# Variance plus epsilon and negated mean of each layernorm group made on VectorE instead of GpSimd

## What was changed

The instructions that make `var_eps` and `neg_mean` leave `row_scales` on GpSimd and are issued by VectorE at the end of `row_moments`, behind a wait for the group's own aggregates. They count on a new semaphore `row_var`, for which GpSimd waits before the power. The semaphore `row_scale` now counts the power alone. The order of everything else stays.

```diff
             def row_scales(n, g):
-                mv, size = moments[n], SIZES[g]
-                pool.wait_ge(moment[n], FIRST[g + 1])
-                nc.gpsimd.tensor_scalar(var_eps[n][:, rows(g)], mv[:, rows(g), 1], XN ** -2, EPS * XN ** -2,
-                                        ALU.mult, ALU.add).then_inc(row_scale[n], 1)
-                nc.gpsimd.tensor_scalar(neg_mean[n][:, rows(g)], mv[:, rows(g), 0], -1.0, 0.0,
-                                        ALU.mult, ALU.add).then_inc(row_scale[n], 1)
-                pool.wait_ge(row_scale[n], 3 * g + 2)
+                size = SIZES[g]
+                pool.wait_ge(row_var[n], 2 * g + 2)
                 nc.gpsimd.tensor_tensor(rstd[n][:, rows(g)], var_eps[n][:, rows(g)], minus_half[:, 0:size],
                                         ALU.pow).then_inc(row_scale[n], 1)
 
             def row_shift(n, g):
-                pool.wait_ge(row_scale[n], 3 * g + 3)
+                pool.wait_ge(row_scale[n], g + 1)
...
                 if t == 0:
-                    pool.wait_ge(row_scale[n], 3 * g + 3)
+                    pool.wait_ge(row_scale[n], g + 1)
...
                 dve.wait_ge(stat[n], FIRST[g + 1])
                 for at in range(FIRST[g], FIRST[g + 1]):
                     nc.vector.bn_aggr(moments[n][:, at, :], stats[n][:, at, :]).then_inc(moment[n], 1)
+                mv = moments[n]
+                dve.wait_ge(moment[n], FIRST[g + 1])
+                nc.vector.tensor_scalar(var_eps[n][:, rows(g)], mv[:, rows(g), 1], XN ** -2, EPS * XN ** -2,
+                                        ALU.mult, ALU.add).then_inc(row_var[n], 1)
+                nc.vector.tensor_scalar(neg_mean[n][:, rows(g)], mv[:, rows(g), 0], -1.0, None,
+                                        ALU.mult).then_inc(row_var[n], 1)
```

More of the change, by code:

```diff
@@ L200, in macaron_kernel @@
             "r_tanh", "i_tanh", "decayed", "squared", "one_minus_square", "rooted"))
-        stat, moment, row_scale, normed, squared_up = ({n: sem(f"{what}{n}") for n in (1, 2, 3)} for what in (
-            "stat", "moment", "row_scale", "normed", "squares_transposed"))
+        stat, moment, row_var, row_scale, normed, squared_up = ({n: sem(f"{what}{n}") for n in (1, 2, 3)} for what in (
+            "stat", "moment", "row_var", "row_scale", "normed", "squares_transposed"))
         tree1, tree3, leaf1_lo, leaf3_lo = map(sem, ("tree1", "tree3", "leaf1_lo", "leaf3_lo"))
```

## What the kernel has to compute

```python
def _layernorm(x, axis=-1, eps=1e-05):
    m = jnp.mean(x, axis=axis, keepdims=True)
    v = jnp.var(x, axis=axis, keepdims=True)
    return (x - m) / jnp.sqrt(v + eps)

# ffn(x):  q = x Wq^T; gate = sigmoid(q routers^T); leaf_prob = product of the gates on each path
#          of a tree 8 levels deep; (leaf_prob leaf_values) Wout^T + b
# attn(x): r = sigmoid(x Wa + ba); i = sigmoid(x Wx + bx); at = sigmoid(Lam) * exp(-r log 8)
#          y[t] = at*y[t-1] + sqrt(1 - at*at) * (i * x)
x = x + 0.5 * ffn(layernorm(x))
x = x + attn(layernorm(x))
x = x + 0.5 * ffn(layernorm(x))
```

## Where the time went without the edit

| | |
|---|---|
| time, median of 3 runs | 249.37 us (248.64 to 249.8) |
| profiled execution, its own time | 248.05 us |
| its span on the slowest core | 246.2 us |
| busy: PE / DVE / ACT / POOL | 223.5 / 195.1 / 167.7 / 92.5 us |
| instructions: DVE / POOL | 477 / 127 |
| chain that ended last | PE 63%, DVE 21%, ACT 6%, issue 4%, DMA 4%, POOL 1% |
| POOL var_eps, line 365 | 15 instructions, 3.7 us busy |
| POOL neg_mean, line 367 | 15 instructions, 3.2 us busy |
| POOL rstd, line 370 | 15 instructions, 13.4 us busy |

### Profiler output for the unedited kernel

How to read it: one execution, slowest core, us unless ns; L and a number is a source line. 1 busy time by engine, 2 the same in 40 slices (tenths; PEclk the granted TensorE clock), 3 DMA queues, 4 the chain that set the end, 5 groups by cost and what they waited for, 6 DMA issues and landing times.

```text
span 246.2 us, 3981 instructions; the slowest of 8 cores (243.8 to 246.2 us)
## 1 busy us (share of the span) xinstructions
PE 223.5 (91%) x1366; PEld 144.8 (59%) x1366; DVE 195.1 (79%) x477; ACT 167.7 (68%) x275; POOL 92.5 (38%) x127
## 2 busy tenths in 40 slices
PE   4399997799999999999998999999999998697894
PEld 4285483686578444765444674445857775376651
DVE  3025888897998995874999999989798999873874
ACT  2503127497596958986975679997799997864620
POOL 1061009549143076506634242858033072063400
PEclk9999999799999999999999999999999999899999
DMA  6999960000004380051030343610504220022106
GB/s 111 240 282 335 330 240 0 0 3 0 1 3 62 109 172 3 0 123 50 0 85 1 89 67 104 129 44 6 167 0 80 94 85 1 3 85 85 72 16 256
DMA packets 10821, 21.75 MB, mean 88 GB/s; under 512 B 1073, under 2 KB 2609, under 8 KB 10546
## 3 DMA queue, kind: packets, MB, share of 16 engines
q1 hardware_dynamic: 10656, 21.50, 31.8%
q10 hardware_dynamic: 146, 0.01, 0.0%
HBM read 9.44 MB, written 4.19 MB: 55 GB/s over the span
## 4 chain that ended last, share of the span: by engine, by line
PE 63%; DVE 21%; ACT 6%; issue 4%; DMA 4%; POOL 1%; SPq 0%; DVEq 0%; ACTq 0%; POOLq 0%
PE psum L1383 32%; PE psum L1389 16%; PE psum L1334 4%; DMA norm<-in_w_q 4%; DVE state L953 4%; DVE stats L847 4%; PE psum L1485 3%; PE psum L1477 2%; PE psum L1439 2%; PE psum L1365 2%; DVE state L946 2%; DVE resid L857 2%; ACT norm L550 1%; ACT gate L532 1%; DVE prob L892 1%
## 5 line engine op out<-in xcount | busy, mean ns | idle before, releaser
L847 DVE BATCH_NORM_STATS2 stats<-resid 128x6 f32<-128x512 f32 x48 | 31.1, 676 | 5.3 <-DMA resid<-in_x 5.2
L550 ACT ACTIVATE norm<-resid,shift,rstd 128x512 f32<-128x512 f32 x32 | 28.2, 930 | 8.7 <-POOL shift L375 8.6
L365 POOL TENSOR_SCALAR var_eps<-moments 128x4 f32<-128x4 f32 (+1 forms) x15 | 3.7, 248 | 70.9 <-DVE moments L852 70.5
L402 POOL TENSOR_TENSOR n2l<-cols,n2h 128x512 f16<-128x512 f32 (+1 forms) x20 | 20.1, 1030 | 25.2 <-ACT n2h L558 21.9
L1383 PE MATMUL psum<-n2h,wxl 128*128 128x512 f16 (+1 forms) x80 | 25.8, 337 | 0.0
L1383 PE MATMUL psum<-n2h,wxh 128*128 128x512 f16 (+1 forms) x80 | 25.8, 336 | 0.0
L1383 PE MATMUL psum<-n2h,wah 128*128 128x512 f16 (+1 forms) x80 | 25.5, 337 | 0.3 <-ACT n2h L486 0.3
L1383 PE MATMUL psum<-n2h,wal 128*128 128x512 f16 (+1 forms) x80 | 25.4, 336 | 0.0
L492 ACT ACTIVATE tanh_r<-psum,columns_s,scales 128x512 f32<-128x512 f32 (+1 forms) x20 | 13.6, 687 | 13.0 <-PE psum L1389 12.9
L402 POOL TENSOR_TENSOR n3l<-norm,n3h 128x512 f16<-128x512 f32 (+1 forms) x12 | 15.3, 1302 | 17.6 <-ACT n3h L558 17.6
L953 DVE TENSOR_TENSOR_SCAN state<-decay,carry,state 128x512 f32<-128x512 f32 (+1 forms) x16 | 19.8, 1260 | 0.1
(11 more groups left out here) (149 smaller groups left out, 578.0 us busy)
## 6 DMA issues: line engine op xcount, KB each, us to landing
out_x<-resid SPq DMA_DIRECT2D x7, 512.0 KB, 2.9
resid<-in_x SPq DMA_DIRECT2D x3, 1024.0 KB, 18.1
cols<-squares_b SPq DMA_DIRECT2D x12, 256.0 KB, 4.5
norm<-squares SPq DMA_DIRECT2D x12, 256.0 KB, 4.7
norm<-in_w_q SPq DMA_DIRECT2D x2, 512.0 KB, 10.3
resid<-in_x SPq DMA_DIRECT2D x2, 512.0 KB, 14.4
norm<-in_w_out SPq DMA_DIRECT2D x2, 512.0 KB, 12.5
state<-in_w_x SPq DMA_DIRECT2D x1, 1024.0 KB, 20.2
```

Of the source, the lines that this page charges most:

```text
L402: nc.gpsimd.tensor_tensor(split_view(nl[n][:, k, :], g), by_token(columns_of(n, g), g, k), split_view(nh[n][:, k, :], g), ALU.subtract).th ...
L550: nc.scalar.activation(to, of, ACT.Identity, bias=shift[n][:, at:at + 1], scale=rstd[n][:, at:at + 1]).then_inc(normed[n], 1)
L847: nc.vector.bn_stats(stats[n][:, at, :], resid[:, at, :]).then_inc(stat[n], 1)
```

## Timing with the edit

The kernel now needs 0.71% more time.

The changed kernel takes 251.05 us (median of 20 runs, 249.44 to 270.53) against 249.46 us for the kernel before in the same series; the ratio is 1.0071 with a 95% interval from 1.0049 to 1.0093, so the change costs about 1.8 us.

What follows compares the result with a forecast made beforehand. It took PE, busy for 91% of the span, as the main engine of the path. DVE delays of 1.0 us, less 0.3 us and perhaps one other late gain, gave about +0.5 us: 249.9 us, range 248.4 to 251.4.

Steps and rivals of the forecast that it cites:

- DVE is held up by 0.26 us per group: On DVE behind each group's aggregates: the next instruction starts at about 70.57 us instead of 70.31, 0.26 us later.
- rstd starts 0.3 us earlier: On POOL (GpSimd) after each group's last aggregate: rstd starts at about 70.72 us instead of 71.03, some 0.3 us earlier.
- Work taken from GpSimd is worth nothing as such, only the latency counts: POOL is busy for 38% of the span, so only the latency from the last aggregate to rstd can count.
- the net of about +0.5 us: Whole kernel: DVE delays of 1.0 us against earlier rstd in the late groups, net about +0.5 us.
- Four groups of 15 are on the path, 1.0 us: DVE delays PE before w2l (37 us), before n1l (72.08 us) and in two groups before 118 us: 4 x 0.26 = 1.0 us.
- The two groups that the forecast placed ahead of the dense DVE work at 118 to 134 us: Two groups ahead of the stretch where DVE is busy 15.67 of 16 us, each counted as 0.26 us of delay.
- The late groups give back 0.3 to 0.5 us: Last group's rstd at 223.71 us, on the chain, comes 0.3 us earlier, and perhaps one other on ScalarE's path.
- The way to the faster side, 248.2 us: PE's backlog hides DVE delays and ScalarE starts rows earlier in three or four late groups: 248.2 us; faster side 0.13.

## Afterwards

### Why the prediction was right in sign and too small

The main cause of the measured loss (ratio 1.0071, 249.46 to 251.05 us) is that PE is put behind by 1.73 us between 34 and 77 us of the span, in two nearly equal parts. This delay is read from the starts of the same matmuls in the kernels' traces, as the mean of the cores. One part is the time that DVE spends on the two added instructions: with these alone added, PE lost 0.76 us there. The other is a collision that GpSimd's own gain brought about: with GpSimd relieved and DVE untouched, PE lost 0.70 us there (0.06 + 0.64), because the last of the products that DVE makes for a gate tree (the leaf product) took at least 1.40 us instead of 0.69. The 0.27 us that are missing in the sum appear only where both meet; 0.14 us of them is one core of eight, on which two products were held up in turn. With both kernels made equal at the clock, by spare matmuls in PE's late idle time, the mean spans of a core still differed by 1.98 +- 0.29 us.

- **DVE is held up by 0.26 us per group: right.** From the start of the aggregates to the next work DVE needs 0.56 us instead of 0.30.
- **rstd starts 0.3 us earlier: right only where GpSimd waits for the aggregates.** There it is 0.28 us by the trace, 0.36 instead of 0.64 us behind the aggregates.
- **Work taken from GpSimd is worth nothing as such, only the latency counts: the step that failed, and with it the net of about +0.5 us.** For layernorm 1, group 3, the aggregates had ended at 54.71 us and GpSimd was busy with other rows until 58.04 us on one core; the power then waited for the pair and began at 58.98 us. Without the pair it began at once behind those rows, a gain of 0.69 to 0.95 us over the eight cores instead of 0.3. The sum also had nothing in it for what an earlier GpSimd runs into. Its next work, the normalising of rows, had begun 0.09 to 0.83 us behind the start of DVE's last leaf product; after the change it began 0.48 to 1.67 us ahead of it. On the core whose lines were read the product took 1.40 us instead of 0.69, and PE waited 0.81 us for it. Making GpSimd late again in that one group, with two spare instructions, lowered the mean span of a core from 247.28 to 246.30 us.
- **Four groups of 15 are on the path, 1.0 us: right in size, partly wrong in place.** With the pair added on DVE alone PE lost 0.84 us up to 206 us: 0.40 up to 57 us, 0.04 up to 65, 0.32 up to 77, 0.08 in the 129 us behind it. The delay before w2l at 37 us and the one before n1l at 72 us were there. The two groups that the forecast placed ahead of the dense DVE work at 118 to 134 us cost almost nothing: from 77 to 206 us PE's time went from 129.13 to 129.16 us. From 118 to 134 us PE was busy for 15.68 of the 16 us before the change, so a late DVE found it with work of its own.
- **The late groups give back 0.3 to 0.5 us: about right, on thin evidence.** On cores whose clock does not fall in the stretch 206-220 us, PE takes 14.01 us instead of 14.28 to 14.30: 0.28 us. That is one core of the changed kernel against three of before. The mean over all cores, 0.68 us for 206-227 us, has falls of the clock in it that were not separated.
- **The way to the faster side, 248.2 us: it did not come about, and it did not fit the forecast's own figures.** It lies below the stated range (from 248.4), and at 0.47% below 249.37 us it is not faster by over 0.5%.

That the measured 251.05 us lies within the range, up to 251.4, is owed to the width of the range: the loss was over three times the forecast +0.5 us, and no term of the sum stood for the collision.

The slowing follows who starts first. In one execution, a core where DVE's product started 0.04 us ahead of GpSimd's rows ran it in 0.69 us, a core where it started 0.16 us behind them in 1.47 us. The Trainium skill, page "SBUF — State Buffer", section "Who interferes with whom", has a rule for it: a DVE instruction with two inputs in SBUF contends with a GpSimd instruction that reads SBUF, the shared port pair is an exclusive lock, and the order of issue decides who waits. Both instructions here are of that kind (the product reads gate and leaf, GpSimd reads resid), and the trace agrees for these rows. It does not for GpSimd's power, which reads SBUF too: before the change the power ran from 58.98 us for 1.06 us, and the product that began within it at 59.22 us took its 0.69 us. The runs show the effect of the order of start; that the port is the reason was not tested apart from it.

The clock has a smaller part. In the profiled execution all eight cores ran at 1.2 GHz instead of 2.4 GHz behind an idle stretch that ended near 228 us (1.96 us long on the core whose lines were read), and the stretch from 227 us to the end grew from 15.50 to 16.69 us. But before the change the clock also fell in other executions: over all readings its mean was 0.9826 before and 0.9797 after, while the profiled execution before had seven cores of eight at full clock there. The Trainium skill, page "TensorE: Matmul & The Clock Gate", section "Part 1: The HAM clock gate", says that the gate follows how busy PE has been recently; that the falls stand behind idle stretches, and vanish from the late part when these are filled, agrees with it.

The size of that part can be estimated by sorting the readings of a core's span by its mean granted clock. In the band from 0.976 to 0.981 the mean span is 246.23 +- 0.15 us before (63 readings) and 247.36 +- 0.11 us after (134): at equal clock the change costs 1.13 +- 0.19 us there (1.8 and 2.3 us in the two higher bands, where the changed kernel has only 13 and 8 readings). In the same band GpSimd relieved alone is 0.42 us above before and the pair added alone 0.85 us (each +- 0.28), so the two parts add up to the whole within the error. The change also moved readings into this band, 134 of 156 instead of 63 of 112; by the band means of the kernel before (246.23, 245.11 and 244.32 us) that is worth an estimated 0.4 us of the 1.69. This agrees with the filled kernels, where the difference was 1.98 +- 0.29 us.

As chances, the forecast gave 0.59 to a change within 0.5% and 0.28 to the slower side where the time came out; with the collision of 0.7 to 1.0 us in the sum it would have stood at +1.2 to +1.5 us.

### What to carry to other kernels

When an engine that is off the path is relieved, look up for each place whether it waits there or comes from a backlog: here it gained 0.28 us where it waited and 0.69 to 0.95 us, all that its two instructions had taken, where it did not. Then look up what it does next and which other engine's work will be running at that moment: GpSimd's normalising of rows from SBUF and DVE's product with two SBUF inputs held each other up, and a start 0.04 us earlier or 0.16 us later decided which of them paid. An added wait and two small instructions on DVE cost 0.26 us each time, and this counts only where PE has no backlog, so count the groups in PE's idle places and not in DVE's dense ones. Compare the same matmul of two traces core by core, and readings of equal clock over many executions, before blaming the clock: one profiled execution had the low clock behind 227 us on one core of eight, where the mean over many executions was much closer to that of the changed kernel.

### What the runs showed that was not expected

Adding two useless instructions to GpSimd, in one group of 15, took 0.98 us off the mean span of a core (standard errors 0.10 and 0.21, the two kernels in different series); in the profiled executions PE gained 0.47 us by it. And in that kernel the collision came whole or not at all: six cores took 8.39 to 8.40 us for the stretch from 57 to 65 us and two took 9.40 us, in the same execution.
